# A fused attention and feed-forward kernel: second latent buffer, other issue queues, and another order of queries, rotary products and maxima

### What is the reference?

```python
x = x + attn(layernorm(x))       # 16 heads, latents of 192 (q) and 64 (kv), rotary part of 64
x = x + ffn(layernorm(x))        # weights rebuilt from control points by a cubic spline
x = x + proj(layernorm(x))
x = x + ffn(layernorm(x))
# attention
q_latent = layernorm(h @ q_a_w.T);  q = [q_latent @ q_b_w.T, rope(q_latent @ q_rope_w.T)]
kv_latent, k_rope = split(h @ kv_a_w.T); kv_latent = layernorm(kv_latent)
k = [kv_latent @ k_part.T, rope(k_rope)];  v = kv_latent @ v_part.T
probs = softmax(q @ k.T / sqrt(192));  out = (probs @ v) @ o_w.T
```

### What does the change do?

The split query latent (`ql1`, `ql2`) gets a second buffer, by the parity of the sequence, and ScalarE's split for the next sequence no longer waits for the last query product of this one. Loads of spline taps, of later sequences and of output weights, and the transfer of finished rows, are issued on ScalarE's queue in place of SyncE's. The maxima go in one transfer for a step in place of two; row scores then read every second query, so that a partition's maxima lie side by side. From step 4 on query products stand ahead of row scores on TensorE, and rotary products ahead of the maxima on VectorE, with the low part of the queries (`q_rest`) behind both and one step further ahead. In the last four steps key scores and exponentials stand ahead of the values.

```diff
--- before.py
+++ after.py
@@ -130,8 +130,8 @@
         cosT = one(attn, "cosT", [P, TT, ROPE])
         sinT = one(attn, "sinT", [P, TT, ROPE])
         xaT = pair(attn, "xaT", [P, KT, SEQ])
-        ql1 = pair(attn, "ql1", [P, SEQ])
-        ql2 = one(attn, "ql2", [P, SEQ], F32R)
+        ql1 = pair(attn, "ql1", [P, 2, SEQ])
+        ql2 = one(attn, "ql2", [P, 2, SEQ], F32R)
         zq = one(attn, "zq", [P, TT, QL])
         xn = one(attn, "xn", [P, TT, HID])
         kr = one(attn, "kr", [P, TT, 2, ROPE])
@@ -369,6 +369,8 @@
             def query(t, dq, bank=Q):
 
                 idx = dq % PAIRS
+                par = (t.b + dq // PAIRS) % 2
+                z_hi, z_lo, z2 = ql1[0][:, par, :], ql1[1][:, par, :], ql2[:, par, :]
                 if idx == 0:
                     t.need(pe, f_lo, 5, 5 * (dq // 8) + (5 if dq else 4))
                 if t.b == 0 and dq in (0, 4):
@@ -379,9 +381,9 @@
                     t.need(pe, qnope_done, 8, dq)
                 for j in range(2):
                     h, cols = 2 * idx + j, bank[:, j * SEQ:(j + 1) * SEQ]
-                    f32r_matmul3(pe, cols, Wq1[0][:, h, :], Wq1[1][:, h, :], ql1[0][:], ql1[1][:], True, False)
-                    pe.matmul(cols, lhsT=Wq2s[:, h, :], rhs=ql2[:], start=False, stop=False, skip_group_check=True)
-                    last = pe.matmul(cols, lhsT=Wq2l[:, h, :], rhs=ql2[:], start=False, stop=True, skip_group_check=True)
+                    f32r_matmul3(pe, cols, Wq1[0][:, h, :], Wq1[1][:, h, :], z_hi, z_lo, True, False)
+                    pe.matmul(cols, lhsT=Wq2s[:, h, :], rhs=z2, start=False, stop=False, skip_group_check=True)
+                    last = pe.matmul(cols, lhsT=Wq2l[:, h, :], rhs=z2, start=False, stop=True, skip_group_check=True)
                 last.then_inc(q_full, 1)
 
             def row_scores(n, i):
@@ -393,7 +395,7 @@
                 if n > 0:
                     pe.wait_ge(max_done, n)
                 for j in range(2):
-                    last = pe.matmul(S1[i][:, j * SEQ:(j + 1) * SEQ], lhsT=QT[0][:, slot, i * P:(i + 1) * P, j],
+                    last = pe.matmul(S1[i][:, j * SEQ:(j + 1) * SEQ], lhsT=QT[0][:, slot, :, j].rearrange("p (q i) -> p i q", i=TT)[:, i, :],
                                      rhs=kT[0][:, b % 2, :], start=True, stop=True)
                 last.then_inc(s1_full, 1)
 
@@ -401,7 +403,7 @@
 
                 b, slot = n // PAIRS, n % RING
                 pe.wait_ge(qT_lo, n + 1)
-                pe.wait_ge(row_set[n % 2], 32 * (n // 2 + 1))
+                pe.wait_ge(row_set[n % 2], 16 * (n // 2 + 1))
                 if n > 0:
                     pe.wait_ge(exp_done, 2 * n + k - 1)
                 else:
@@ -469,29 +471,33 @@
                 if n == 3:
                     turn_k(t, 1)
                     turn_q(t, 1, U)
+                if 4 <= n < LAST - LEAD:
+                    query(t, s + LEAD)
                 if n + 1 < LAST:
                     row_scores(n + 1, 0)
                     row_scores(n + 1, 1)
                 if n == 0:
                     key_scores(n, 0)
                     key_scores(n, 1)
-                if n + LEAD < LAST:
+                if n < 4:
                     query(t, s + LEAD)
-                if 0 < n < LAST and n % 2 == 0:
+                if 0 < n < LAST - 4 and n % 2 == 0:
                     key_scores(n, 0)
                     key_scores(n, 1)
+                if n == PAIRS // 2 + 2:
+                    join_output(3)
                 if n % 2 == 0 and 0 <= n // 2 - 1 < GROUPS:
                     values(n // 2 - 1)
                 if n % 2 == 0 and 0 <= (n - 6) // 2:
                     output((n - 6) // 2)
-                if 0 < n < LAST and n % 2 == 1:
+                if 0 < n < LAST and (n % 2 == 1 or n >= LAST - 4):
                     key_scores(n, 0)
                     key_scores(n, 1)
                 if n == 1:
                     latents(t, 1, 0)
                     latents(t, 1, 1, O)
-                if 2 <= n <= PAIRS // 2 + 1:
-                    join_output(n - 2)
+                if 3 <= n <= PAIRS // 2 + 1:
+                    join_output(n - 3)
                 if s == 4 and b + 2 < NB:
                     turn_x(t, 2)
                 if s == 5 and b + 2 < NB:
@@ -643,10 +649,10 @@
 
             def split_q(t, dj, bank=F, sooner=0):
                 t.need(act, f_full, 5, 5 * dj + 5 - sooner)
-                if dj:
-                    t.need(act, q_full, 8, 8)
-                copy(ql1[0][:], bank[:, 0:SEQ])
-                copy(ql2[0:QK2, :], bank[0:QK2, SEQ:2 * SEQ]).then_inc(f_hi, 1)
+                t.need(act, q_full, 8, 8 * (dj - 1))
+                par = (t.b + dj) % 2
+                copy(ql1[0][:, par, :], bank[:, 0:SEQ])
+                copy(ql2[0:QK2, par, :], bank[0:QK2, SEQ:2 * SEQ]).then_inc(f_hi, 1)
 
             def query_weights_rope(g):
 
@@ -693,6 +699,31 @@
                 for w in range(3):
                     last = copy((rows_s if m == 0 else sprod)[:, w, :], basis_s[:, m, :], scale=ctrl_s[:, w, m:m + 1])
                 last.then_inc(tap_mul, 1)
+
+            def load_taps(b):
+
+                if b > 0:
+                    act.wait_ge(tap_mul, b * TAPS)
+                act.dma_start(basis_s[:].rearrange("p m c -> p (m c)"), basis[b]).then_inc(basis_loaded, 16)
+                act.dma_start(ctrl_s[:], ctrl[b]).then_inc(basis_loaded, 16)
+
+            def rows(b):
+
+                if b == 0:
+                    act.wait_ge(bo_kept, PAIRS // 2)
+                act.wait_ge(tap_add, (b + 1) * (TAPS - 1))
+                act.dma_start(Wn[:, :, b, :], rows_s[:]).then_inc(rows_kept, 16)
+
+            def next_x(b):
+
+                tiles = slice(b * TT, (b + 1) * TT)
+                act.dma_start(X[:, :].rearrange("p (t d) -> p t d", d=HID)[:, tiles, :],
+                              x.rearrange("t p d -> p t d")[:, tiles, :]).then_inc(x_loaded[b], 16)
+
+            def output_heads(r):
+
+                heads = slice(4 * r, 4 * r + 4)
+                act.dma_start(wo_s[:, heads, :], wo[:, heads, :]).then_inc(o_loaded[r], 16)
 
             def q_nope(t, dq, bank=Q):
                 t.need(act, q_full, 8, dq + 1)
@@ -719,31 +750,43 @@
                     split_x(t, 1)
                 if s == 2 and 1 <= b < NB - 1:
                     split_k(t, 1)
-                if s == 3 and 1 <= b < NB - 1:
-                    split_q(t, 1)
                 if n == 3:
                     split_k(t, 1)
                     split_q(t, 1, U)
-                if 3 <= n <= PAIRS // 2 + 2:
-                    output_weights(n - 3)
+                if 4 <= n <= PAIRS // 2 + 2:
+                    output_weights(n - 4)
                 if n + 2 < LAST:
                     q_split(n + 2)
+                if n < 4:
+                    output_heads(n)
+                if n == 1:
+                    next_x(2)
+                if s == 5 and b + 3 < NB:
+                    next_x(b + 3)
+                if s == 0 and b >= 1 and n < LAST:
+                    rows(b - 1)
+                if s == 3 and 1 <= b < NB - 1:
+                    split_q(t, 1)
                 if s == 5 and b + 2 < NB:
                     split_x(t, 2)
                 if n + LEAD < LAST:
                     q_nope(t, s + LEAD)
+                if n == PAIRS // 2 + 2:
+                    output_weights(3)
+                if s == 7 and n + 1 < LAST:
+                    load_taps(b + 1)
                 if s == 2 and b >= 1 and b + 2 < NB:
                     x_norm(t, 2)
                 taps = [m for m in range(TAPS) if n < LAST and tap_step(b, m) == s]
                 for m in taps:
                     if n % 2 == 0 and s > 0:
                         tap_products(t, m)
-                if 0 < n < LAST and n % 2 == 0:
+                if 0 < n < LAST - 4 and n % 2 == 0:
                     exps(n, 0)
                     exps(n, 1)
                 if n % 2 == 0 and 0 <= n // 2 - 1 < GROUPS:
                     u_copy(n // 2 - 1)
-                if 0 < n < LAST and n % 2 == 1:
+                if 0 < n < LAST and (n % 2 == 1 or n >= LAST - 4):
                     exps(n, 0)
                     exps(n, 1)
                 for m in taps:
@@ -751,6 +794,8 @@
                         tap_products(t, m)
                 if n == 3:
                     x_norm(t, 2)
+                if n == LAST - 1:
+                    rows(NB - 1)
                 if n == LAST:
                     split_mx(Step(0, 0), 0, 0)
                 for u in units_at(n):
@@ -790,6 +835,7 @@
             query_weights_rope(0)
             query_weights(0, 0)
             query_weights(0, 1)
+            load_taps(0)
             split_q(t0, 0, ST0, 1)
             split_k(t0, 0, 1)
             x_norm(t0, 1)
@@ -875,8 +921,9 @@
 
             def split_q(t, dj, bank=F, sooner=0):
                 t.need(dve, f_hi, 3, 3 * dj + 3 - sooner)
-                minus(ql1[1][:], bank[:, 0:SEQ], ql1[0][:])
```

(50 more changed lines are left out.)

### What did one profiled run look like?

How to read it: one execution, slowest core, us unless ns; L and a number is a source line. 1 busy time by engine, 2 the same in 40 slices (tenths; PEclk the granted TensorE clock), 3 DMA queues, 4 the chain that set the end, 5 groups by cost and what they waited for, 6 DMA issues and landing times.

```text
span 769.2 us, 12510 instructions
## 1 busy us (share of the span) xinstructions
PE 732.6 (95%) x4260; PEld 598.6 (78%) x4260; DVE 473.8 (62%) x840; ACT 364.6 (47%) x696; POOL 281.2 (37%) x250
## 2 busy tenths in 40 slices
PE   8779999899999999999889999999999999999997
PEld 8766767676776866766568888888788888888886
DVE  5788868787786867866746353534565664536233
ACT  3548566666657657465754233332233333333221
POOL 7676767576675766564732000000001000000000
PEclk9999999999999999999999999999999999999999
DMA  9143424224142232414201300000000000000000
GB/s 303 27 118 83 110 54 119 45 67 119 37 125 54 59 105 50 109 46 115 55 15 49 138 1 1 0 0 1 1 1 0 1 1 0 28 1 27 1 28 28
DMA packets 51785, 40.79 MB, mean 53 GB/s; under 512 B 32401, under 2 KB 40209, under 8 KB 51601
## 3 DMA queue, kind: packets, MB, share of 16 engines
q1 hardware_dynamic: 51584, 39.75, 19.1%
q10 hardware_dynamic: 144, 0.33, 0.1%
HBM read 26.16 MB, written 2.23 MB: 37 GB/s over the span
## 4 chain that ended last, share of the span: by engine, by line
PE 87%; DVE 7%; issue 4%; POOL 1%; ACT 0%; DVEq 0%; SPq 0%; ACTq 0%; POOLq 0%
PE ps L83 20%; PE ps L84 20%; PE ps L85 19%; PE ps L439 8%; PE ps L422 7%; PE ps L396 3%; PE ps L295 3%; DVE Qt L926 2%; PE ps L384 1%; DVE negmax L907 1%; PE ps L383 1%; PE ps L301 1%; PE ps L589 1%; DVE QT_lo L813 1%; PE ps L330 1%
## 5 line engine op out<-in xcount | busy, mean ns | idle before, releaser
L1057 DVE SCALAR_TENSOR_TENSOR htmp<-ps,silu 128x512 f32<-128x512 f32 x64 | 44.3, 692 | 141.0 <-PE ps L85 131.5
L907 DVE TENSOR_REDUCE negmax<-ps 128x4 fp32r<-128x1024 f32 x64 | 78.2, 1222 | 62.8 <-PE ps L396 62.0
L1257 POOL TENSOR_TENSOR mrstd<-mvare,half 128x4 f32<-128x4 f32 x12 | 16.4, 1367 | 265.7 <-DVE mvare L1034 265.7
L626 ACT ACTIVATE H_hi<-htmp 128x512 fp32r<-128x512 f32 x80 | 50.6, 632 | 128.2 <-DVE htmp L1057 128.2
L774 ACT ACTIVATE silu<-ps 128x512 f32<-128x512 f32 x80 | 47.8, 598 | 106.4 <-PE ps L85 106.4
L1170 POOL TENSOR_TENSOR Qt<-Qt,turned 128x512 f32<-128x512 f32 x64 | 83.3, 1301 | 30.5 <-issue 19.9
L1218 POOL TENSOR_TENSOR rows_s<-rows_s,sprod 128x768 f32<-128x768 f32 x40 | 75.3, 1882 | 44.2 <-ACT sprod L626 44.2
L675 ACT ACTIVATE E<-ps 128x512 f32<-128x512 f32 x128 | 72.4, 591 | 20.7 <-PE ps L85 15.7
L926 DVE TENSOR_TENSOR Qt<-ps,cs_s 64x1024 f32<-64x1024 f32 x63 | 77.4, 1228 | 2.9 <-PE ps L384 1.0
L84 PE MATMUL ps<-Wd_lo,H_hi 128*128 128x256 f32 x256 | 72.4, 283 | 0.0
L85 PE MATMUL ps<-Wd_hi,H_lo 128*128 128x256 f32 x256 | 72.4, 283 | 0.0
(11 more groups left out here) (164 smaller groups left out, 1863.9 us busy)
## 6 DMA issues: line engine op xcount, KB each, us to landing
rB<-rdram SPq DMA_DIRECT2D x64, 128.0 KB, 3.0
turned<-Qt SPq DMA_DIRECT2D x126, 64.0 KB, 2.0
basis_s<-in_basis SPq DMA_DIRECT2D x8, 768.0 KB, 4.3
Wn<-rows_s SPq DMA_DIRECT2D x8, 384.0 KB, 5.7
X<-in_x SPq DMA_DIRECT2D x8, 256.0 KB, 3.2
QT_hi<-negmax SPq DMA_DIRECT2D x128, 1.0 KB, 2.0
wo_s<-in_wo SPq DMA_DIRECT2D x4, 512.0 KB, 4.0
out_x<-X SPq DMA_DIRECT2D x4, 512.0 KB, 2.9
```

The costliest lines, as they stand in the source:

```text
L626: return act.activation(dst, src, ACT.Copy, **kw)
L907: dve.tensor_reduce(negmax[:, n % 2, :, :], ps[:, 0:2, :].rearrange("p i (j k) -> p i j k", k=SEQ), AX.X, ALU.max, negate=True).then_inc(m ...
```

### How long did it take before?

| what | value |
|---|---|
| median of 3 runs | 773.79 us (773.04 to 775.78) |
| profiled execution | 771.42 us, span 769.2 us |
| PE busy | 732.6 us (95%) |
| DVE, ACT, POOL busy | 473.8, 364.6, 281.2 us |
| PE busy of 60 us, from 175 to 235 us | 56.45 us |
| PE busy of 55 us, 60 to 115; of 60 us from 115, 235, 295 | 53.38; 57.56, 56.23, 57.02 us |
| share of the chain that ended last | PE 87%, DVE 7%, issue 4% |
| issue of one transfer of maxima on SyncE | 0.6 us median, two for each step |

### Faster or slower?

Change in run time: +3.0%.

| what | before | after |
|---|---|---|
| median | 774.78 us (4 runs, 773.04 to 775.94) | 797.50 us (4 runs, 796.89 to 800.34) |
| ratio to before, 95% interval | | 1.0302 (1.0268 to 1.0337) |
| profiled execution's span | 769.2 us | 798.5 us |
| first matmul of the feed-forward part at | 411.17 us | 440.41 us |
| PE busy | 732.6 us (95%) | 763.2 us (96%) |

The change made the kernel slower by 3%. The forecast was 770 us, within 760 to 781. In the two traces the first matmul of the feed-forward part starts 29.2 us later, and the spans differ by 29.3 us: all of it is lost in attention. The medians lie 22.7 us apart; the profiled execution of before (771.42 us) was a short one and that of after (800.34 us) the longest of its four.

What follows compares the result with a forecast made beforehand. TensorE was taken to set the time in mid-attention (56.5 of 60 us busy). 773.8 - 14 - 2 + 14 gave about 772 us, with the likeliest put at 770 because the waits given back were less sure; 8 in 10 within 760 to 781.

Steps and rivals of the forecast that it cites:

- Row scores counted at 4 x 0.12 us: TensorE after an odd step's query products: four row-score products at 0.12 us each, within 3.5 us of work before key scores.
- The 14 us of TensorE's idle time: Attention, 60 to 355 us: TensorE idles about 14 us, mostly in a few gaps ahead of query products.
- The one at step 1 of a sequence: Recurring TensorE wait: the rotary product stands on VectorE behind maxima and statistics; moving it ahead of maxima removes the wait.
- All 14 us removed: Attention, 60 to 355 us: second latent buffer and rotary products ahead of maxima remove all TensorE idle time, -14 us.
- The gap at the first query product of the next sequence: TensorE waits 1.12 us at 197 us until the split latent may be overwritten; the second latent buffer removes this.
- 14 us given back by key scores that wait for the maxima: Even steps: key scores wait about 1 us, or 0.2 behind latents; about 2 us a sequence, seven sequences, +14.
- The strongest way to the slower side: Key scores of every second step wait 1.5 us for maxima, 32 times: +48 against -16 less latents' hiding, about 785 us.
- the 21 us that latents were to hide: In the 785 us case, latents between hide part of the key scores' waits; the prediction gave that part no size.
- Last four steps, -2: End of attention: key scores ahead of values in the last four steps may shorten it, -2 us.
- loads on ScalarE's queue, nothing: Loads leave SyncE for ScalarE, which has room; counted as no change in time.

### Why was the prediction wrong?

The main cause of the slowdown is a pair of losses. The first is the weight load of row scores, which the single transfer of the maxima forced to read every fourth float: put alone into the kernel before, it took 788.0 us against 773.1, +15 us. The second is the new order: with the order alone undone, the changed kernel took 783.3 us in place of 797.5, -14.2 us. What lies between the two kernels, 788.0 and 783.3 us, is the rest of the change: second latent buffer, queues, one transfer and the last steps, some 5 us of gain. 15 - 5 + 14.2 makes up the 23 to 24 us measured; the 5 is itself a difference, and along other paths the parts have other sizes. The order of query and rotary products alone took 807.7 us, and the changed kernel with row scores fast again, and with it two transfers, took 811.6 us. The two traces alone would put the whole loss on row scores and the query products beside them (28.8 of 29.2 us, from the start of each matmul to the start of the next, waits left out); the share of the order shows only when it is undone.

- **Row scores counted at 4 x 0.12 us after the change: wrong, and the term that was missing.** The new reading has a spacing of 16 bytes where it was 8. The weight load of 128 columns rose from 196 to 329 ns (median), the four products of a step from 0.48 to 0.93 us, 29 us in 64 steps. The page of the profile shows row scores rising from 3% to 6% of the chain. The diff had this line and the prediction named only the transfer that it served. The Trainium skill says under "Advanced Engine Details and Errata", section "SBUF Cachelines", that SBUF has lines of 16 bytes and that at least two hits on a line are needed for full performance. By that rule a spacing of 8 bytes, two floats of a line, is free and one of 16 bytes is not, and the trace agrees, with 196 and 329 ns.
- **The 14 us of TensorE's idle time read as gaps ahead of query products: half of it was misread.** From 60 to 425 us, 16.3 us of waits have no named releaser. 6.7 us of them, 1.12 us in each of six sequences, stand ahead of the first query product of the next sequence, as the prediction said. The other 9.5 us stand ahead of key scores. The one at step 1 of a sequence, which the prediction gave to the rotary product behind the statistics, ended 0.09 us after a transfer of the maxima had landed (183.83 and 183.92 us). The two transfers of that step took 3.8 and 4.6 us from issue to landing, beside the loads of spline taps, where the prediction counted 2.0. Without any transfer of the maxima the kernel before took 763.5 us in place of 773.3, these waits were gone, and waits for the rotary product of 0.6 to 1.7 us took their place (5.7 us).
- **All 14 us removed: wrong.** Waits from 60 to 425 us were 20.4 us before and 19.6 us after. The gap at the first query product of the next sequence was to vanish with the second latent buffer. ScalarE's half of the split did come early, but VectorE's half stood behind the rotary product (1.23 us) and the maxima (1.22 us) of the same step, and TensorE waited 6.9 us for it in six sequences. The inputs of the latents, which had hardly been waited for (0.6 us in the whole run), cost 4.9 us for the same reason. With those two put ahead of the rotary product the kernel took 790.6 us, 7.0 us less. The buffer does what was forecast: with the old order and two buffers the six gaps fell from 1.12 to 0.21 us each. The new order took that back.
- **14 us given back by key scores that wait for the maxima, about 2 us in each sequence: the mechanism exists, its size and its place were wrong.** In the changed kernel such waits did not grow. They were 9.5 us in 9 waits before and 4.6 us in 6 after, one for a sequence and not one in every even step. As an estimate, row scores that are 0.45 us longer, and stand twice between the query products and those key scores, fill 0.9 us, about the wait that was forecast. With row scores at full speed the mechanism shows: with the order alone, key scores waited 20.4 us, and the transfers cost 38 us in all (807.7 us with, 769.8 us without) against 10 us in the old order (773.3 and 763.5). With row scores fast again in the changed kernel, and two transfers, all that was won came back as waits, 23 of 29 us ahead of key scores, and the time rose by 14 us.
- **The strongest way to the slower side, 785 us through a wait of 1.5 us in every second step:** the side was right and the order is more than half of the loss, but the key scores' wait did not make the time of the changed kernel. Its own terms, 773.8 + 48 - 16, give 806 us; it has no working for the 21 us that latents were to hide. The order alone took 807.7 us, with waits of another pattern: 14 in place of 32.
- **Last four steps, -2, and loads on ScalarE's queue, nothing:** both are within the gain of about 5 us that the runs do not divide, so neither was tested by itself. On the new queue the loads still meet the maxima: the transfers that key scores waited for at the turn of a sequence took 3.2 to 4.1 us to land in the changed kernel, and 4.7 to 5.3 us in the changed kernel with the old order.

### What carries over to other kernels?

A transfer made simpler by a new numbering is paid for at every other reader of the tile: look at the spacing that each weight load gets, in bytes, before counting what the transfer saves. When an operation is moved ahead on an in-order engine, list everything that now stands behind it and who waits for that; here the producers of the next stage's inputs stood behind, and the waits that had been removed came back under another name. In a loop with little slack the costs of two changes don't add: the spaced weight load and the order cost 15 and 35 us alone, and 23 us together with the rest of the change. And where a helper holds many products under one line, read the waits by tile: the line alone hid that more than half of them were ahead of key scores.

### What did the runs show of the hardware?

- A weight load of 128 x 128 floats at a spacing of 8 bytes took 196 ns, at 16 bytes 329 ns (medians). For a product with 256 moving columns that was the difference between 0.12 us a product, with the load hidden behind the matmul, and 0.23 us.
- From issue to landing a transfer of 1 KB took 2.0 us in the median, and 3.8 and 4.6 us where the loads of a sequence's spline taps (768 KB) and the transfer of finished rows (384 KB) were under way, at 178 to 184 us of the kernel before. The Trainium skill, under "DMA: Bandwidth & Descriptors", section "Anatomy of one DMA — SWDGE (gpsimd) path", gives a fixed cost of about 2.0 us for a transfer issued by GpSimd. These were issued by SyncE, and the median of 2.0 us in the trace is of the same size.
- Leaving out the 128 transfers took 10 us from the kernel before; the 9.5 us of waits ahead of key scores went with them.
- The granted clock was lower where TensorE waited more. From 295 to 355 us it was 1.00 of full before (57.0 of 60 us busy), 0.97 after (56.5 us) and 0.94 with the order alone (51.5 us); a mean between the two levels of 2.4 and 1.2 GHz. Over the whole run it was 0.996 before, 0.989 after and 0.985 with the order alone. As an estimate, 0.007 of 798.5 us, some 6 us, of the loss after may be clock; no run parts it from the waits, and executions of the kernel before themselves lay between 0.989 and 0.997.
